# Gated cross-attention layer: split and reordered first loads, an earlier split of Wq, and identity products ahead of the first work

**Trace summary.** The page is one execution under the profiler, slowest core; times in us unless marked ns, Lnnn a source line. Parts: engine busy times, 40 slices in busy tenths (PEclk is TensorE's granted clock), DMA queues, the critical chain, the costliest instruction groups (busy, mean ns, idle before and its releaser), DMA issues.

```text
span 335.8 us, 7623 instructions
## 1 busy us (share of the span) xinstructions
PE 305.4 (91%) x2703; PEld 262.1 (78%) x2703; DVE 210.0 (63%) x528; ACT 241.5 (72%) x885; POOL 113.9 (34%) x116
## 2 busy tenths in 40 slices
PE   0488999999999999999999999999999988778885
PEld 0358788787989798979897989788888876778775
DVE  1326547885778568865986597658645842667451
ACT  3227978786989688968896888788878776675420
POOL 5024545333423342435243524253434332012000
PEclk9999999999999999999999999999999999979986
DMA  6970000072000000000000000000000000001211
GB/s 156 364 244 2 1 2 1 2 183 69 2 1 2 4 0 3 2 0 2 2 2 2 0 3 0 2 2 2 2 0 3 2 0 2 2 2 62 96 33 62
DMA packets 10036, 11.09 MB, mean 33 GB/s; under 512 B 727, under 2 KB 9135, under 8 KB 9999
## 3 DMA queue, kind: packets, MB, share of 16 engines
q1 hardware_dynamic: 9199, 9.67, 9.5%
q10 hardware_dynamic: 560, 0.53, 0.5%
q0 software_dynamic: 240, 0.41, 0.4%
HBM read 8.51 MB, written 2.10 MB: 32 GB/s over the span
## 4 chain that ended last, share of the span: by engine, by line
PE 79%; ACT 8%; DVE 4%; DMA 4%; issue 3%; POOL 0%; ACTq 0%; DVEq 0%
PE y_ps L880 14%; PE proj_ps L880 12%; PE scores_ps L944 10%; PE probT_ps L955 9%; PE attn_ps L966 9%; PE misc_a L880 6%; PE proj_ps L924 4%; DMA slot_in<-in_L_xattn_Wq_dram 4%; PE scores_ps L880 3%; PE proj_ps L931 3%; ACT prob L379 3%; PE misc_b L1011 2%; ACT logit L340 1%; PE misc_b L1019 1%; PE scores_ps L1049 1%
## 5 line engine op out<-in xcount | busy, mean ns | idle before, releaser
L267 POOL TENSOR_TENSOR prob<-prob,prob_rec 128x480 f32<-128x480 f32 x64 | 64.1, 1010 | 148.1 <-DVE prob_rec L648 148.1
L379 ACT ACTIVATE prob<-scores_ps,neg_max 128x120 f32<-128x120 f32 x256 | 88.1, 377 | 2.9 <-DVE neg_max L637 2.8
L379 ACT ACTIVATION_READ_ACCUMULATOR prob<-scores_ps,neg_max 128x1 f32 x256 | 57.5, 225 | 0.0
L637 DVE TENSOR_REDUCE neg_max<-scores_ps 128x8 f32<-128x960 f32 x32 | 36.9, 1152 | 25.7 <-PE scores_ps L944 25.5
L340 ACT ACTIVATE attn_h<-attn_ps 128x512 fp32r<-128x512 f32 x32 | 19.1, 598 | 32.9 <-PE attn_ps L966 32.9
L880 PE MATMUL proj_ps<-xT_h,wq_h 128*128 128x256 f32 x128 | 39.4, 308 | 0.8 <-ACT k_t L340 0.8
L955 PE MATMUL probT_ps<-ident,prob 128*120 128x128 f32 x256 | 40.0, 279 | 0.0
L340 ACT ACTIVATE probT<-probT_ps 120x512 f32<-120x512 f32 x64 | 38.3, 599 | 1.4 <-PE probT_ps L955 1.4
L944 PEld LDWEIGHTS scores_ps<-k_t,q_t 64*128 64x128 f32 x512 | 31.8, 191 | 9.0 <-issue 8.0
L944 PE MATMUL scores_ps<-k_t,q_t 64*128 64x120 f32 x512 | 37.7, 287 | 1.0 <-ACT prob L379 1.0
L955 PEld LDWEIGHTS probT_ps<-ident,prob 128*120 128x120 f32 x256 | 27.9, 137 | 12.0 <-issue 11.9
(11 more groups left out here) (167 smaller groups left out, 701.3 us busy)
## 6 DMA issues: line engine op xcount, KB each, us to landing
out_dram<-out_t SPq DMA_DIRECT2D x8, 256.0 KB, 2.1
x_all<-in_x_dram SPq DMA_DIRECT2D x1, 1536.0 KB, 15.3
slot_in<-in_L_xattn_Wo_dram SPq DMA_DIRECT2D x1, 1024.0 KB, 17.1
w_t<-in_L_ffn_w_dram SPq DMA_DIRECT2D x1, 1024.0 KB, 9.9
x_all<-in_x_dram SPq DMA_DIRECT2D x2, 256.0 KB, 8.2
slot_in<-in_L_xattn_Wq_dram ACTq DMA_DIRECT2D x1, 512.0 KB, 12.0
wk<-in_L_xattn_Wk_dram SPq DMA_DIRECT2D x1, 512.0 KB, 8.5
wv<-in_L_xattn_Wv_dram SPq DMA_DIRECT2D x1, 512.0 KB, 11.1
```

The source lines that it names most:

```text
L267: nc.gpsimd.tensor_tensor(pr, pr, prob_rec[:, i % 2, u, :, :].unsqueeze(3).broadcast_to([P, 2, NT, M]), ALU.mult).then_inc(prob_ready, 1)
L379: last = nc.scalar.activation(prob[:, i % 2, u, h, t, :], scores_ps[:, h, j:j + M], ACT.Exp, bias=neg_max[:, i % 2, h, u, t:t + 1], accum_ ...
L637: V.tensor_reduce(neg_max[:, i % 2, :, :, :].rearrange("p h u t -> p h (u t)"), scores_ps[:, :, 0:4 * M].rearrange("p h (j m) -> p h j m", ...
```

**Starting point.**

- median of 3 runs: 340.18 us (338.64 to 341.76)
- profiled execution: time: 337.65 us
- profiled execution: span: 335.8 us
- busy: TensorE, ScalarE, VectorE, GpSimd: 305.4, 241.5, 210.0, 113.9 us
- TensorE busy, 0 to 30 us, of the stretches 0-8, 8-12, 12-15.4, 15.4-18, 18-21.2, 21.2-24, 24-26, 26-30: 0, 2.15, 0, 2.03, 2.90, 2.07, 2.00, 2.96 us
- TensorE busy, 30-43 and 43-60 us: 12.56 of 13, 17.00 of 17 us
- Wo's load issued: 6.03 us

**Reference program.**

```python
def cross_attention(q, kv, Wq, Wk, Wv, Wo, bo):          # INNER = 1024
    qh, kh, vh = heads(q @ Wq), heads(kv @ Wk), heads(kv @ Wv)
    attn = softmax(einsum('bhnd,bhmd->bhnm', qh, kh) * 64 ** -0.5)
    return merge(einsum('bhnm,bhmd->bhnd', attn, vh)) @ Wo + bo

x = x + tanh(g_xattn[0]) * cross_attention(layernorm(x), ctx, Wq, Wk, Wv, Wo, bo)
x = x + tanh(g_ffn[0]) * soft_moe(layernorm(x))   # dispatch softmax, gelu experts, combine softmax
```

**Change tried.** The loads of the front are cut differently and put on other queues: Wk in two halves, Wq in three column groups (256, 256, 512) in place of two of 512, the context as batch 0 and batches 1 to 7, the cross-attention gate on GpSimd's queue in place of ScalarE's. GpSimd forms the remainder of the second and third group of Wq before it issues the loads of the small vectors. The context is transposed in groups of 1, 3 and 4 batches in place of 4 and 4. The first k and v projections get PSUM banks of their own, and TensorE multiplies the identity with itself 24 times before its first transpose.

```diff
+        WQ = (slice(0, 2 * P), slice(2 * P, 4 * P), slice(4 * P, INNER))
+        CTX = ((0, 1), (1, 4), (4, B))
+        def ctx_group(b):
+            return [b < last for _, last in CTX].index(True)
 ...
         def _(sp):
             sp.dma_start(x_all[:, 0, :, :], rows(x[0, :, :], P)).then_inc(x0_loaded, 16)
-            sp.dma_start(ctx_all[:, :, :], ctx_kv.rearrange("b m k -> m b k")).then_inc(ctx_loaded, 16)
-            sp.dma_start(wk[:, :], Wk).then_inc(wk_loaded, 16)
+            sp.dma_start(wk[:, 0:INNER // 2], Wk[:, 0:INNER // 2]).then_inc(wk0_loaded, 16)
+            sp.dma_start(wq_raw[:, :, WQ[1]], rows(Wq, P)[:, :, WQ[1]]).then_inc(wq_loaded[1], 16)
             sp.dma_start(wv[:, :], Wv).then_inc(wv_loaded, 16)
-            sp.dma_start(wq_raw[:, :, half], rows(Wq, P)[:, :, half]).then_inc(wq_loaded[1], 16)
+            sp.dma_start(wq_raw[:, :, WQ[2]], rows(Wq, P)[:, :, WQ[2]]).then_inc(wq_loaded[2], 16)
+            sp.dma_start(wk[:, INNER // 2:INNER], Wk[:, INNER // 2:INNER]).then_inc(wk_loaded, 16)
             sp.dma_start(x_all[:, 1, :, :], rows(x[1, :, :], P)).then_inc(x1_loaded, 16)
+            sp.dma_start(ctx_all[:, 1:B, :], ctx_kv[1:B, :, :].rearrange("b m k -> m b k")).then_inc(ctx_loaded, 16)
             sp.dma_start(x_all[:, 2:B, :, :], ...).then_inc(x_loaded, 16)
             sp.dma_start(wo_raw, rows(Wo, P)).then_inc(wo_loaded, 16)
 ...
         def _(pool):
+            pool.dma_start(gates[:, 0:1], g_xattn.partition_broadcast(P)).then_inc(gate0_loaded, 16)
+            for c in range(1, 3):
+                pool.wait_ge(wqh_ready, c + 1)
+                nc.gpsimd.tensor_tensor(wq_l[:, :, WQ[c]], wq_raw[:, :, WQ[c]], wq_h[:, :, WQ[c]].bitcast(F32),
+                                        ALU.subtract).then_inc(wql_rest_ready, 1)
             pool.dma_start(bo_t[:, :], bo.partition_broadcast(P)).then_inc(small_loaded, 16)
 ...                                   # five more loads of small vectors
-            pool.wait_ge(wqh_ready, 2)
-            nc.gpsimd.tensor_tensor(wq_l[:, :, half], ...).then_inc(wql_half_ready, 1)
 ...
         def _(act):
-            act.dma_start(gates[:, 0:1], g_xattn.partition_broadcast(P)).then_inc(gates_loaded, 16)
             act.dma_start(gates[:, 1:2], g_ffn.partition_broadcast(P)).then_inc(gates_loaded, 16)
-            act.dma_start(wq_raw[:, :, half], rows(Wq, P)[:, :, half]).then_inc(wq_loaded[0], 16)
+            act.dma_start(ctx_all[:, 0, :], ctx_kv[0, :, :]).then_inc(ctx0_loaded, 16)
+            act.dma_start(wq_raw[:, :, WQ[0]], rows(Wq, P)[:, :, WQ[0]]).then_inc(wq_loaded[0], 16)
 ...
-            act.wait_ge(gates_loaded, 32)
+            act.wait_ge(gates_loaded, 16)
+            act.wait_ge(gate0_loaded, 16)
             nc.scalar.activation(tanhs[:, :], gates[:, :], ACT.Tanh).then_inc(tanh_ready, 1)
             nc.scalar.preload_act_table_set("natural_log_exp_and_others")
             guess1(0)
+            ctxT_copy(0)
             wq_high(0)
-            ctxT_copy(0)
             xT_high(0)
             k_copy(0)
             wq_high(1)
+            wq_high(2)
             v_copy(0)
 ...
                 if i == -1:
                     ctxT_copy(1)
                     wo_high(0)
+                if i == 0:
+                    ctxT_copy(2)
 ...
             pe.wait_ge(ident_ready, 1)
+            for _ in range(24):
+                nc.tensor.matmul(scores_ps[:, 0, 0:P], ident[:, :], ident[:, :], start=True, stop=True)
             transpose_ctx(0)
+            pe.wait_ge(wk0_loaded, 16)
+            project_k(0)                       # into y_ps in place of proj_ps
             xT(0)
-            pe.wait_ge(wk_loaded, 16)
-            project_k(0)
-            pe.wait_ge(k_ready, 1)
             pe.wait_ge(wql_ready, 1)
             project_q(0)
-            pe.wait_ge(q_ready, 1)
             pe.wait_ge(wv_loaded, 16)
             project_v(0)                       # into attn_ps in place of proj_ps
 ...
-                    if i == 0:
-                        pe.wait_ge(wql_half_ready, 1)
+                    if i <= 0:
+                        pe.wait_ge(wql_rest_ready, i + 2)
                     project_q(i + 2)
 ...
                 if i == -1:
+                    pe.wait_ge(wk_loaded, 16)
                     transpose_ctx(1)
+                if i == 0:
+                    transpose_ctx(2)
```

More of the change, by code:

```diff
@@ L159, in flamingo_layer @@
         x0_loaded, x1_loaded, x_loaded, ctx_loaded = sem("x0_loaded"), sem("x1_loaded"), sem("x_loaded"), sem("ctx_loaded")
-        wq_loaded, wo_loaded = [sem(f"wq_loaded{i}") for i in range(2)], sem("wo_loaded")
+        wq_loaded, wo_loaded = [sem(f"wq_loaded{i}") for i in range(3)], sem("wo_loaded")
+        ctx0_loaded, wk0_loaded, gate0_loaded = sem("ctx0_loaded"), sem("wk0_loaded"), sem("gate0_loaded")
         wk_loaded, wv_loaded = sem("wk_loaded"), sem("wv_loaded")
@@ L164, in flamingo_layer @@
         consts, ident_ready, tanh_ready, bo_ready = sem("consts"), sem("ident_ready"), sem("tanh_ready"), sem("bo_ready")
-        wqh_ready, wql_ready, wql_half_ready = sem("wqh_ready"), sem("wql_ready"), sem("wql_half_ready")
+        wqh_ready, wql_ready, wql_rest_ready = sem("wqh_ready"), sem("wql_ready"), sem("wql_rest_ready")
         woh_ready, wol_ready = sem("woh_ready"), sem("wol_ready")
@@ L222, in _ @@
         def _(sp):
-            half = slice(INNER // 2, INNER)
             sp.dma_start(x_all[:, 0, :, :], rows(x[0, :, :], P)).then_inc(x0_loaded, 16)
-            sp.dma_start(ctx_all[:, :, :], ctx_kv.rearrange("b m k -> m b k")).then_inc(ctx_loaded, 16)
-            sp.dma_start(wk[:, :], Wk).then_inc(wk_loaded, 16)
+            sp.dma_start(wk[:, 0:INNER // 2], Wk[:, 0:INNER // 2]).then_inc(wk0_loaded, 16)
+            sp.dma_start(wq_raw[:, :, WQ[1]], rows(Wq, P)[:, :, WQ[1]]).then_inc(wq_loaded[1], 16)
             sp.dma_start(wv[:, :], Wv).then_inc(wv_loaded, 16)
-            sp.dma_start(wq_raw[:, :, half], rows(Wq, P)[:, :, half]).then_inc(wq_loaded[1], 16)
+            sp.dma_start(wq_raw[:, :, WQ[2]], rows(Wq, P)[:, :, WQ[2]]).then_inc(wq_loaded[2], 16)
+            sp.dma_start(wk[:, INNER // 2:INNER], Wk[:, INNER // 2:INNER]).then_inc(wk_loaded, 16)
             sp.dma_start(x_all[:, 1, :, :], rows(x[1, :, :], P)).then_inc(x1_loaded, 16)
+            sp.dma_start(ctx_all[:, 1:B, :], ctx_kv[1:B, :, :].rearrange("b m k -> m b k")).then_inc(ctx_loaded, 16)
             sp.dma_start(x_all[:, 2:B, :, :], x[2:B, :, :].rearrange("b (t p) d -> p b t d", p=P)).then_inc(x_loaded, 16)
@@ L256, in _ @@
             pool.dma_start(b2_in[:, :], b2).then_inc(small_loaded, 16)
-            half = slice(INNER // 2, INNER)
-            pool.wait_ge(wqh_ready, 2)
-            nc.gpsimd.tensor_tensor(wq_l[:, :, half], wq_raw[:, :, half], wq_h[:, :, half].bitcast(F32),
-                                    ALU.subtract).then_inc(wql_half_ready, 1)
             def normalise(i, u):
@@ L333, in _ @@
         def _(act):
-            half = slice(0, INNER // 2)
-            act.dma_start(gates[:, 0:1], g_xattn.partition_broadcast(P)).then_inc(gates_loaded, 16)
             act.dma_start(gates[:, 1:2], g_ffn.partition_broadcast(P)).then_inc(gates_loaded, 16)
-            act.dma_start(wq_raw[:, :, half], rows(Wq, P)[:, :, half]).then_inc(wq_loaded[0], 16)
+            act.dma_start(ctx_all[:, 0, :], ctx_kv[0, :, :]).then_inc(ctx0_loaded, 16)
+            act.dma_start(wq_raw[:, :, WQ[0]], rows(Wq, P)[:, :, WQ[0]]).then_inc(wq_loaded[0], 16)
             def copy(dst, src, scale=1.0):
@@ L359, in ctxT_copy @@
                 act.wait_ge(ctxT_done, j + 1)
-                copy(ctxT[:, 4 * j:4 * j + 4, :].rearrange("p b m -> p (b m)"), misc_b[:, 0:4 * M]).then_inc(ctxT_ready, 1)
+                first, last = CTX[j]
+                copy(ctxT[:, first:last, :].rearrange("p b m -> p (b m)"), misc_b[:, 0:(last - first) * M]).then_inc(ctxT_ready, 1)
             def k_copy(c):
@@ L364, in k_copy @@
                 wait(act, scores_done, 2 * c - 2)
-                copy(k_t[:, c % 2, :, :].rearrange("p j m -> p (j m)"), proj_ps[:, 0:4 * M]).then_inc(k_ready, 1)
+                copy(k_t[:, c % 2, :, :].rearrange("p j m -> p (j m)"), (y_ps if c == 0 else proj_ps)[:, 0:4 * M]).then_inc(k_ready, 1)
             def v_copy(c):
@@ L369, in v_copy @@
                 wait(act, attn_done, 2 * c - 2)
-                copy(v_t[:, c % 2, :, :].rearrange("m j d -> m (j d)"), proj_ps[0:M, :]).then_inc(v_ready, 1)
+                copy(v_t[:, c % 2, :, :].rearrange("m j d -> m (j d)"), (attn_ps if c == 0 else proj_ps)[0:M, :]).then_inc(v_ready, 1)
             def exps(i, u):
@@ L455, in wq_high @@
             def wq_high(c):
-                n = slice(c * INNER // 2, (c + 1) * INNER // 2)
                 act.wait_ge(wq_loaded[c], 16)
-                copy(wq_h[:, :, n], wq_raw[:, :, n]).then_inc(wqh_ready, 1)
+                copy(wq_h[:, :, WQ[c]], wq_raw[:, :, WQ[c]]).then_inc(wqh_ready, 1)
```

(23 more changed lines are left out.)

**Effect.** Change in run time: -1.3%.

The changed kernel takes 333.89 us (332.84 to 335.12, 4 runs) beside 339.41 us (337.26 to 341.76, 4 runs) of the kernel before: a ratio of 0.9867, 95% interval 0.9825 to 0.9908. That is 5.5 us less by the medians and 4.5 us by the ratio. The profiled execution took 332.84 us. All ratios here leave out the few executions that took over 1.5% longer than the fastest of the same kernel, while medians and ranges keep them.

What follows compares the result with a forecast made beforehand. It took the first 30 us as bound by waits on Wq's first half, no engine, with TensorE nearly always busy from about 40 us. Scores 8 us earlier, not all kept: 340.2 - 6.4 = 333.8 us, range 331.0 to 338.0.

Steps and rivals of the forecast that it cites:

- Wq should land near 10 us: Front loads: a smaller part of Wq, asked for early, lands near 10 us instead of 13.8; first q product set near 13.
- this step: First q product: identity products bring TensorE to its later rate, so it takes 1.44 instead of 2.92 us, ending near 14.5.
- The gate on GpSimd's queue: Cross-attention gate load: through GpSimd's queue, it may make the tanh and first normalisation wait some 2 us.
- This cap: Front: Wo lands near 23 us, its rounding precedes the k copy that following products need; no gain beyond 7 us.
- The sum: Whole front: scores start near 16 us, 8 us earlier; not all stays, so 6.4 us come off the total.
- The rival: Front: slow identity products past 14 us delay transposes, late gate and vectors stall engines, context copy costs 0.6; 342 us, chance 0.04.

**Why the prediction was right, and where its sum was not.**

The forecast was 333.8 us, faster, in a range of 331.0 to 338.0; measured were 333.89 us. The total is right, but some terms are not, and they cancelled: that the sum came within 0.1 us is luck. The gain was forecast as 6.4 us and came out as 5.5 by the medians, with the kernel before at 339.41 us in place of 340.18.

The main cause: in the kernel before, two chains of the front stood behind the landing of Wq's first half at 13.8 us: the q product's own operands, and, through the order of ScalarE's copies, the context's copy, the k projection and its copy, for whose bank the q product waited. The change frees both, and TensorE, after multiplying the identity 24 times, does the freed k projection at a higher rate (1.12 in place of 2.03 us). The second maxima, a fixed mark after the front, start 5.46 us sooner (31.19 to 25.73). With all loads put back as before, 3.32 us of that stay; the loads alone bring 2.28. The two nearly add up, so at the mark the split is about two fifths loads, three fifths order, banks and identity products. In the kernel before, swapping two lines alone, so that ScalarE copies the context ahead of rounding Wq, moved the mark by 2.94 us. From the mark on nearly all of the whole change's gain is kept: at the last maxima 5.14 us, in the spans of the two profiled executions 4.8, in the medians 5.5 (4.5 by the ratio). The times of the parts do not repeat that split: beside the kernel before, the loads alone take 3.2 us off, everything but the loads 2.1 and the swap alone 1.5. Each mark comes from one execution, and the tail behind the last maxima took 66.5 us in one trace and 69.2 in another, so how the total divides is less certain than what moved in the front.

- "Wq should land near 10 us" and be what is gained: it landed at 7.3 us. But it was then no longer what the q product waited for, and the prediction did not name the other chain, the k projection behind Wq's rounding and in the q product's bank. It saw the right stretch and put the earlier start of the q product down to the load alone.
- The q product was to take 1.44 in place of 2.92 us, the identity products bringing TensorE to its later rate: this step failed. It took 2.90 us, as before. The products raised the rate, and it was lost again before the q product was reached: TensorE idled 1.7 us ahead of the k projection, and the granted clock went from 1.00 to 0.50 near 12.7 us, during the token transposes, and came back near 19.5 us. A second gap of 1.5 us lay behind the fall, right ahead of the q product. With 11 more products in the two gaps the clock stayed at 1.00, the q product took 1.66 us, and 2.3 us came off at the mark. The 24 products of the change bring 1.56 us all the same, through the k projection, the transposes and part of the first scores: without them the mark is at 27.29 in place of 25.73 us. The Trainium skill, in "TensorE: Matmul & The Clock Gate" (Part 1: The HAM clock gate), says that the throttled state is the default and that activity releases it; the case agrees, with k at 2.03 us after idling and 1.12 us after the products.
- The gate on GpSimd's queue was to make the tanh wait some 2 us: the size was right, it ran at 8.81 in place of 6.85 us. But the tanh takes both gates, and the later of the two landed only about 0.6 us later (7.4 in place of 6.8 us; that gate itself, 2.6 us later). The rest is a load of ScalarE's function table of 1.28 us, which ran at 2.32 us before, ahead of the wait, and now came behind it at 7.51 us. The change waits for the gates by two waits in place of one, and with the loads fully back, the gates on their old queue and the two waits kept, the table load still stood behind one gate's landing (at 4.80 us). With a tanh of a constant ahead of the waits the load ran at 2.41 us and the q product started 0.93 us sooner; in the profiled execution the clock also stayed up and 3.2 us came off at the mark, while the median fell by 1.6 us. The Trainium skill, in "ScalarE: Activation LUTs" (What ACT_TABLE_LOAD costs), gives 1283 ns for the load, as here, and about 1380 ns more for a drain; here the tanh starts 0.02 us after the load's end, so the trace shows no such drain behind the load.
- Beyond 7 us the front was to gain nothing, since Wo would land near 23: Wo landed at 21.2 us and was rounded at 24.60, right behind the context's copy, without waiting. This cap did not bind, nor did it with 8.7 us gained at the mark by the early tanh (31.19 to 22.52). It was close only with the 11 more products, where Wo landed at 22.45 us and its rounding began at 22.47.
- The sum said that the first scores start 8 us earlier and took 1.6 us off again. They started 5.07 us earlier (23.92 to 18.85); the q product took 1.46 us more than forecast and started 1.3 us later than forecast (14.31 in place of 13 us), behind the later tanh, and the two make nearly all of the difference.
- Slower did not happen. The rival had the 24 products last past 14 us at TensorE's starting rate; the rate rose while they ran, and they ended at 9.3 us. The context's transpose stood behind them, but its copy had to wait for ScalarE until 10.67 us anyway, and without the products the k projection started no sooner (11.16 beside 11.06 us). The later small vectors stalled nothing at the mark.

Left open: the separate banks, mixed with the clock (0.63 us when put back); which of the two cut loads, Wk or the context, let Wq through (9.2 in place of 11.8 us for the same 512 KB), or whether it was that the loads behind them were issued later; what makes the tail behind the last maxima 66.5 or 69.2 us long; and in how many executions of the changed kernel the clock falls as it did in the one that was traced.

**What to carry to other kernels.**

When a front waits for a load, list everything that stands behind that load in each engine's program order, not only what reads it: in the traces, moving one copy ahead of the wait moved the mark by 2.94 us, and all the reordered loads alone by 2.28 (the times put the loads ahead, 3.2 to 1.5 us). Products that only raise TensorE's rate have to reach up to the first work that counts: here they stopped short of it, and the longest product of the front took 2.90 in place of 1.66 us. And a second wait ahead of an activation can move its table load behind the data; here a dummy activation of the same function kept it early (2.41 in place of 7.51 us).

**What the runs showed of the hardware.**

The granted clock in the records is not always what the front had: it reads 1.00 in the kernel before while twelve matmuls took 2.92 us, as long as at a recorded 0.50 in the changed one. A fall of the grant from 1.00 to 0.50 came 1.6 us behind an idle stretch of 1.68 us on TensorE, and no fall came when that stretch was 0.45 us long, though 1.46 us of idling followed. The 48 passes of the same 24 products took 7.02 to 8.55 us in different executions. A table load of 1.28 us ran at 2.32 us, ahead of the data, where one wait stood before its activation, and behind one gate's landing, at 4.80 and 7.51 us, where two did. The same 512 KB on one queue landed in 9.2 us where two loads of the other queue were cut in two pieces each, and in 11.8 us where they were whole. The Trainium skill, in "DMA: Bandwidth & Descriptors" (Queues, rings and completion order), says that each DMA engine takes turns between queues packet by packet; no run here shows the turns themselves.
